# Run sums by destination on TensorE, edge count times b2 in PSUM, one semaphore clear per part

**Trace summary.** How to read it: one execution, slowest core, us unless ns; L and a number is a source line. 1 busy time by engine, 2 the same in 40 slices (tenths; PEclk the granted TensorE clock), 3 DMA queues, 4 the chain that set the end, 5 groups by cost and what they waited for, 6 DMA issues and landing times. The chain is left out here.

```text
span 3704.9 us, 40353 instructions
## 1 busy us (share of the span) xinstructions
PE 1344.4 (36%) x4314; PEld 798.9 (22%) x4314; DVE 2839.6 (77%) x13000; ACT 1808.6 (49%) x7178; POOL 2344.5 (63%) x2412
## 2 busy tenths in 40 slices
PE   0011220002553545555510354677772441222221
PEld 0000000001223532222200122455551110222220
DVE  7875673735996977999969798587884888777775
ACT  0001222302882226888850487488884882355553
POOL 7765763766775527777740577377775771477776
PEclk9997555556777877777755677788885555555555
DMA  2213331024544633444411444344442441333331
GB/s 59 64 49 95 128 121 27 1 75 140 157 142 139 194 117 113 130 131 130 131 38 82 160 155 133 107 147 146 146 131 91 156 156 36 58 77 73 73 73 47
DMA packets 210231, 391.48 MB, mean 106 GB/s; under 512 B 52155, under 2 KB 133233, under 8 KB 208318
## 3 DMA queue, kind: packets, MB, share of 16 engines
q1 hardware_dynamic: 130270, 241.94, 18.8%
q0 software_dynamic: 77952, 140.46, 16.4%
q10 hardware_dynamic: 1888, 7.89, 0.6%
HBM read 216.57 MB, written 176.55 MB: 106 GB/s over the span
## 5 line engine op out<-in xcount | busy, mean ns | idle before, releaser
L1383 POOL DMA_INDIRECT big<-sums,s_dstart_i x392 | 374.9, 956 | 267.6 <-issue 135.9
L2519 POOL DMA_INDIRECT v_y<-mixed,dst_start_i x196 | 188.2, 960 | 156.7 <-POOLq L970 91.4
L2212 POOL DMA_INDIRECT out_rows<-g_result,s_scatter x196 | 206.9, 1056 | 91.7 <-issue 56.5
L906 POOL DMA_INDIRECT gd_ring<-in_x,dst_gather x196 | 185.7, 948 | 99.1 <-issue 55.2
L2212 POOL DMA_INDIRECT out_rows<-v_result,d_scatter x196 | 196.2, 1001 | 77.0 <-issue 57.3
L1318 POOL DMA_INDIRECT back<-record,edge_of x196 | 190.1, 970 | 84.7 <-issue 55.2
L2254 POOL DMA_INDIRECT big<-mixed_m,src_start_i x196 | 187.2, 955 | 74.4 <-issue 59.4
L612 POOL DMA_INDIRECT big<-in_x,src_gather x196 | 190.8, 973 | 67.5 <-issue 61.2
L1072 POOL DMA_INDIRECT big<-hidden,src_start_i x196 | 187.7, 958 | 66.9 <-issue 58.5
L1075 POOL DMA_INDIRECT aj<-hidden_aj,dst_start_i x196 | 188.1, 960 | 59.7 <-issue 59.1
L1841 ACT ACTIVATE zn_below<-psum 125x512 f32<-125x512 f32 (+1 forms) x108 | 49.0, 526 | 348.1 <-PE psum L1894 343.8
(11 more groups left out here) (601 smaller groups left out, 6776.0 us busy)
## 6 DMA issues: line engine op xcount, KB each, us to landing
sums<-big SPq DMA_DIRECT2D x14, 1848.0 KB, 5.9
zc_x<-in_x SPq DMA_DIRECT2D x38, 625.0 KB
out_rows<-zc_result SPq DMA_DIRECT2D x38, 625.0 KB
zn_x<-in_x SPq DMA_DIRECT2D x36, 625.0 KB
out_rows<-zn_result SPq DMA_DIRECT2D x36, 625.0 KB
hidden<-h_hid SPq DMA_DIRECT2D x28, 462.0 KB
x_dst<-gd_ring SPq DMA_DIRECT2D x28, 448.0 KB, 2.5
hr_keys<-sorted_keys SPq DMA_DIRECT2D x28, 448.0 KB
```

What stands on the lines that cost most here:

```text
L906: gp.indirect_dma_start(out=ring[:, t % RING, :], out_offset=None, in_=B["x"], in_offset=bass.IndirectOffsetOnAxis(ap=B["dst_gather"][:, t ...
L1383: gp.indirect_dma_start(out=big[:, t, :], out_offset=None, in_=B["sums"][layer], in_offset=bass.IndirectOffsetOnAxis(ap=B["s_dstart_i"][:, ...
L2212: gp.indirect_dma_start(out=B["out"], out_offset=bass.IndirectOffsetOnAxis(ap=B[name][:, t:t + 1], axis=0), in_=result[c % 2][:, g, :], in ...
L2519: gp.indirect_dma_start(out=ys[c % 2][:, g, :], out_offset=None, in_=B["mixed"], in_offset=bass.IndirectOffsetOnAxis(ap=B["dst_start_i"][: ...
```

**Starting point.**

| what | value |
|---|---|
| median of 3 runs | 3712.22 us (3710.36 to 3714.82) |
| the profiled execution | 3706.64 us, span 3704.9 us |
| DVE busy | 2839.6 us (77%) |
| POOL busy | 2344.5 us (63%) |
| ACT busy | 1808.6 us (49%) |
| PE busy | 1344.4 us (36%) |
| mean granted TensorE clock | 0.682 |

**Task.**

```python
def _L1_gnn_ref(H, edge_index, edge_attr, W1, b1, W2, b2, gamma, beta):
    src, dst = (edge_index[0], edge_index[1])
    Hj = H[src]
    feat = jnp.concatenate([Hj, edge_attr], axis=-1)
    h = jax.nn.gelu(feat @ W1 + b1, approximate=False)
    m = h @ W2 + b2
    agg = jax.ops.segment_sum(m, dst, num_segments=H.shape[0])
    x = H + agg
    mu = jnp.mean(x, axis=-1, keepdims=True)
    var = jnp.mean((x - mu) ** 2, axis=-1, keepdims=True)
    return (x - mu) * jax.lax.rsqrt(var + EPS) * gamma + beta
...
x = _layernorm(x + _L0_gnn_ref(x, edge_index, ...), axis=-1)
x = _layernorm(x + _L1_gnn_ref(x, edge_index, edge_attr_3, ...), axis=-1)
```

**Modification.** Part `su` and its scans are dropped. The edges of parts `u` and `v` are laid out by tiles of 128 consecutive edges (edge 128 t + p at partition p, column t). In `v`, `RunSums` compares the 128 keys of a tile with each other (`picks`, VectorE) and multiplies the edge rows by the resulting 0/1 matrix on TensorE (`sums`); the same matrix times b2 goes into the PSUM bank ahead of the product by W2. Runs that cross tiles are mended in a 29th chunk, `FIXED`, of two columns of 98 rows. A new class `Targets` in part `m0` makes the keys, starts, heads and counts by tiles, with DMAs on ScalarE's queue. 24 record gathers move from `se0` to `m0`. A part's semaphores go to the clear in one list.

```diff
-SHARES = (24, 126, 46)
+SHARES = (48, 102, 46)
...
 def semaphore(nc, ctx, name):
     handle = nc.alloc_semaphore(name)
-    ctx.callback(nc.clear_and_free_semaphores, [handle])
+    ctx.taken.append(handle)
     return handle
 def phase(nc):
     ctx = ExitStack()
+    ctx.taken = []
     ctx.callback(nc.all_engine_barrier, sem_only=True)
+    ctx.callback(nc.clear_and_free_semaphores, ctx.taken)
     return ctx
...
+class Targets:
+    def send_keys(self, act):
+        act.dma_start(keys[1:EP + 1].rearrange("(p t) -> p t", t=T), B["dst_key"][:, :]).then_inc(self.keys_kept, 16)
...
+        act.wait_ge(self.spread, 1)
+        act.dma_start(B["d_counts"].rearrange("(p t) -> p t", t=T), self.count[:, :]).then_inc(self.counts_kept, 16)
...
+    def counts(self, dve):
+        v.tensor_tensor_scan(count[:, ::-1], q["next"][:, ::-1], B["ex"][:, ::-1], 0.0, ALU.mult, ALU.add).then_inc(self.counted, 1)
+        dve.wait_ge(self.from_later, 1)
...
+        propagate(dve, nc, B, "d", fin, count[:, :], self.count, B["ai2_s"], self.sent, self.came, 1, 5)
...
 class RunSums:
     def picks(self, dve, c, pair, slot):
...
+            else:
+                ins = self.nc.vector.tensor_scalar(out, keys, self.key_t[:, at], None, ALU.is_equal)
...
-    running_sums(nc, B, "d", None, "su_")
     with phase(nc) as ctx:
...
                 if second:
-                    dve.wait_ge(fixed, c)
                     dve.wait_ge(product, c)
-                    for g, o in enumerate(bank_rows(ps, 2)):
-                        ins = vec.scalar_tensor_tensor(out=z[other][:, g, :], in0=rows_["mb2"][:, :],
-                                                       scalar=full[other][:, g, 129:130], in1=o, op0=ALU.mult, op1=ALU.add)
-                    ins.then_inc(counted, 1)
...
-                        ins = vec.scalar_tensor_tensor(out=z[other][:, g, :], in0=z[other][:, g, :], scalar=1.0,
+                        ins = vec.scalar_tensor_tensor(out=z[other][:, g, :], in0=moved[g], scalar=1.0,
                                                        in1=ys[other][:, g, :], op0=ALU.mult, op1=ALU.add,
                                                        accum_out=total[:, g:g + 1])
                     fin.after(ins)
+                    dve.sem_inc(counted, 1)
...
-                        ins = fix_step(nc, B, "d", full[slot][:, g, :], c * G + g, extra)
+                    runs.picks(dve, c, pair, slot)
...
-            turns(dve, C, 3, body, [(fin, 5)])
+            turns(dve, C + 1, 3, body, [(fin, 5)])
...
-                    ins = nc.tensor.transpose(o, full[slot][:, g, 0:D], B["ident"][:, :])
+                    runs.sums(pe, c, slot, bank_rows(ps, 0))
...
                 pe.wait_ge(counted, c)
-                for g, o in enumerate(bank_rows(ps, 2)):
-                    ins = nc.tensor.matmul(o, flipped[:, g * D:g * D + D], B["m2s"][:, :], start=True, stop=True)
+                for g, o in enumerate(bank_rows(ps, 2)[0:tiles(c)]):
+                    if tiles(c) == G:
+                        nc.tensor.matmul(o, runs.pick[slot][:, g, :], rows_["mb2"][:, :], start=True, stop=False)
+                    ins = nc.tensor.matmul(o, flipped[:, g * D:g * D + D], B["m2s"][:, :], start=tiles(c) != G, stop=True)
...
-            table = B["x_dst"].rearrange("(p t) d -> p t d", t=T)
+            table = B["x_dst"].rearrange("(t p) d -> p t d", p=P)
...
+            gp.wait_ge(done, C + 1)
+            scatter_fixed(gp, B["out"], B["d_fix_out"], lambda a: result[0][0:TH, a, :], fixed)
```

More of the change, by code:

```diff
@@ L935, in _, with propagate @@
             sp.wait_ge(stored, 16)
-def propagate(dve, nc, B, o, fin, values, out, spare, sent, came, turn):
+def propagate(dve, nc, B, o, fin, values, out, spare, sent, came, turn, bank=None):
     q = B["orders"][o]
@@ L1099, in conv_edges @@
         crossings = Crossings(nc, ctx, B) if layer == 0 else None
+        targets = Targets(nc, ctx, B, crossings) if layer == 0 else None
         block = ctx.enter_context(nc.Block())
@@ L1160, in _ @@
                 crossings.tensor_turn(pe)
+                targets.tensor_turn(pe)
         @block.scalar
         def _(act):
+            if layer == 0:
+                targets.send_keys(act)
             act.wait_ge(shifted, 1)
             nc.scalar.activation(ex[:, :], tmp[3][:, :], ACT.Exp).then_inc(exp_up, 1)
+            if layer == 0:
+                targets.send_counts(act)
     running_sums(nc, B, "d", ex, f"se{layer}_", (lambda inner: Records(nc, inner, B, 1)) if layer == 0 else None)
@@ L1301, in tensor_turn, with __init__, sb, by_tiles @@
                                            self.B["ident"][0:TH, 0:TH])
+        ins.then_inc(self.turned, 1)
+class Targets:
+    def __init__(self, nc, ctx, B, crossings):
+        self.nc, self.B = nc, B
+        self.place, self.earlier = crossings.place, crossings.earlier
+        self.own, self.counted, self.from_later, self.sent, self.came, self.spread = (
+            semaphore(nc, ctx, "t_" + n) for n in ("own", "counted", "from_later", "sent", "came", "spread"))
+        self.keys_kept, self.places_kept, self.starts_in, self.keys_in, self.ends_in, self.last_up, self.last_kept = (
+            semaphore(nc, ctx, "t_" + n) for n in ("keys_kept", "places_kept", "starts_in", "keys_in", "ends_in", "last_up",
+                                                   "last_kept"))
+        self.last_in, self.counts_kept, self.counts_in, self.floats_up, self.turned, self.over_up, self.over_kept = (
+            semaphore(nc, ctx, "t_" + n) for n in ("last_in", "counts_kept", "counts_in", "floats_up", "turned", "over_up",
+                                                   "over_kept"))
+        def sb(n, shape, dt=F32):
+            return ctx.enter_context(nc.sbuf_tensor("t_" + n, shape, dt))
+        self.starts_i = [sb(f"starts_i{n}", [TH, FIXED, P], I32) for n in range(2)]
+        self.by_tile = [sb(f"by_tile{n}", [TH, FIXED, P]) for n in range(4)]
+        self.count = sb("count", [P, T])
+        self.first, self.last, self.start, self.owns, self.out = (
+            sb(n, [TH, FIXED]) for n in ("first", "last", "start", "owns", "out"))
+        self.last_row, self.over = sb("last_row", [TH, T]), sb("over", [TH, FIXED, T])
+        self.heads = sb("heads", [P, T])
+    def by_tiles(self, flat):
+        return flat.rearrange("(a p r) -> p a r", a=FIXED, r=P)
+    def send_keys(self, act):
+        B, keys = self.B, self.B["d_keys"]
+        act.dma_start(keys[0:1].rearrange("(p t) -> p t", p=1), B["front"][:, :]).then_inc(self.keys_kept, 16)
+        act.dma_start(keys[1:EP + 1].rearrange("(p t) -> p t", t=T), B["dst_key"][:, :]).then_inc(self.keys_kept, 16)
+        act.dma_start(B["d_places"].rearrange("(p t) -> p t", t=T), B["orders"]["d"]["start"][:, :]).then_inc(self.places_kept, 16)
+        for dest, source in zip(self.starts_i, (B["starts_src"], B["starts_dst"])):
+            act.dma_start(dest[:, :, :], self.by_tiles(source[0:EP])).then_inc(self.starts_in, 16)
+        act.dma_start(B["d_fix_start"][0:TH, :], self.by_tiles(B["starts_dst"][0:EP])[:, :, P - 1],
+                      allow_slow_non_contiguous=True).then_inc(self.ends_in, 16)
+        act.wait_ge(self.keys_kept, 32)
+        act.dma_start(self.last[:, :], self.by_tiles(keys[1:EP + 1])[:, :, P - 1], allow_slow_non_contiguous=True)\
+           .then_inc(self.last_up, 16)
+        act.dma_start(self.first[:, :], self.by_tiles(keys[1:EP + 1])[:, :, 0], allow_slow_non_contiguous=True)\
+           .then_inc(self.ends_in, 16)
+        act.dma_start(self.by_tile[2][:, :, :], self.by_tiles(keys[1:EP + 1])).then_inc(self.keys_in, 16)
+        act.dma_start(self.by_tile[3][:, :, :], self.by_tiles(keys[0:EP])).then_inc(self.keys_in, 16)
+        act.wait_ge(self.places_kept, 16)
+        act.dma_start(self.start[:, :], self.by_tiles(B["d_places"])[:, :, P - 1], allow_slow_non_contiguous=True)\
+           .then_inc(self.ends_in, 16)
+        act.wait_ge(self.last_up, 16)
+        act.dma_start(B["d_tile_last"].rearrange("(a p) -> p a", p=TH), self.last[:, :],
+                      allow_slow_non_contiguous=True).then_inc(self.last_kept, 16)
+        act.wait_ge(self.spread, 1)
+        act.dma_start(B["d_counts"].rearrange("(p t) -> p t", t=T), self.count[:, :]).then_inc(self.counts_kept, 16)
+        act.wait_ge(self.last_kept, 16)
+        act.dma_start(self.last_row[:, :], B["d_tile_last"].rearrange("(a t) -> a t", a=1).to_broadcast([TH, T]))\
+           .then_inc(self.last_in, 16)
+    def send_counts(self, act):
+        B = self.B
+        act.wait_ge(self.counts_kept, 16)
+        act.wait_ge(self.over_up, 2)
+        act.dma_start(B["d_fix_count"][0:TH, :], self.by_tiles(B["d_counts"])[:, :, P - 1],
+                      allow_slow_non_contiguous=True).then_inc(self.counts_in, 16)
+        act.dma_start(B["d_over_tiles"], self.over[:, :, :]).then_inc(self.over_kept, 16)
+        act.wait_ge(self.counts_in, 16)
+        act.wait_ge(self.over_kept, 16)
```

(130 more changed lines are left out.)

121 lines of the change are left out of this document (72 added, 49 removed).

**Forecast.** VectorE's scans were taken to bound the dropped part and GpSimd's indirect DMAs the last part. 3712 less 69.5 for scans, less 82 for clears, plus 8 for the 29th chunk gave 3568 us, between 3543 and 3620 us.

**After the run.** The kernel now needs 2.4% less time.

The changed kernel takes 3620.49 us (median of 3, 3620.41 to 3624.35) against 3712.22 us before: a ratio of 0.9756, 95% interval 0.9734 to 0.9778, or 91.7 us. The forecast was 3568 us, a gain of 144.

A forecast was written before the change was run, and what follows sets the result against it.

The forecast's parts named there:

- The dropped scans save 69.5 us: Between edge part and last part: only VectorE works, 260 scans take about 67 us, with carry and barrier about 69.5 us.
- The last part is bounded by GpSimd's indirect DMAs: Last part: 388 indirect DMAs and idle time before them fill 522 of 535 us; VectorE and TensorE changes cost nearly nothing.
- The slower end that was feared: Last part: clears stay and W2's product, waiting for PSUM, lengthens 28 chunks from 18 to 21.5 us; about 3755 us.
- The 29th chunk costs 8 us: End of the last part: four more indirect DMAs and one more landing, estimated at 8 us.
- The clears go for 82 us: Between parts: some 380 semaphores cleared while every engine waits cost 88 us; one short clear per part saves about 82.
- 12 us, or 0.23 us per semaphore: Hand-over behind the part with 51 semaphores: 2811.4 to 2825.3 us, less about 2 us landing, was taken as clearing.
- The second gap that I took as agreement: Hand-over behind the part with five semaphores: 1.16 us, again taken as 0.23 us per semaphore.
- Moving 24 gathers from the second to the first of three parts changes nothing: Record gather parts: GpSimd issues the 24 gathers either way, and they should hide the first layer's new work; no change.
- The two other ends: Whole kernel: about 3655 us if a list is cleared one by one; about 3755 us if chunks also lengthen.

**Why the prediction was right about the gain and wrong about its size.**

The gain of 91.7 us has two causes that add up. Clearing the semaphores of a part in one list is worth 52.0 us: with one clear per semaphore put back, the changed kernel took 3672.5 instead of 3620.5 us. The sums on TensorE are worth the other 39.4 us against the kernel before: they drop the part of scans, in which only VectorE worked, and leaving that part out took 67.6 us off the kernel before; some 28 us of it are lost again elsewhere, above all in longer hand-overs behind the moved gathers, at the start of the last part and in the source-ordered part.

- *The dropped scans save 69.5 us.* Right: the kernel before without them was 67.6 us faster, and GpSimd's wait ahead of the last part fell from 91.4 to 23.6 us.
- *The last part is bounded by GpSimd's indirect DMAs, so VectorE's fewer steps and TensorE's added work count for nothing there.* Right for the running chunks: 475.9 us from first to last scatter, 474.2 before, and 475.9 us also with the product by b2 taken out. The slower end that was feared, each chunk lengthened from 18 to 21.5 us, did not come. Wrong for the start of the part, where the pipeline is still empty: the first scatter came 61.7 us after the first gather instead of 52.5, because VectorE waits for twice as many matmuls, most of them at the lower clock (5.7 us in the first chunk against 1.83 for half of them at the higher). Without the product by b2 it came after 50.6 us. That the added TensorE work costs nothing was taken from the full pipeline alone.
- *The 29th chunk costs 8 us.* About right: 4.5 us for its two scatters and their wait, and at most 1.7 us more ahead of them.
- *The clears go for 82 us.* This is the step that failed most: "12 us, or 0.23 us per semaphore". The mechanism was right, and the size was off: a clear costs 0.134 us, and the term is worth 52.0 us, measured both ways (48.9 us for 364 clears taken out of the kernel before, 52.0 us for 389 put back into the changed one; an interval of 6 us is 0.02 us per clear, so the third digit is luck). I had charged the whole gap between two parts, less 2 us for a DMA's landing, to the clears. In the kernel before with one clear per part, 8.1 of that gap of 15.0 us stay. The second gap that I took as agreement, 1.16 us with five semaphores, became 0.67 us with one: 0.12 us for each clear and 0.5 us of something else, in a hand-over with no DMA to wait for. That two gaps of different kinds gave one quotient was chance. Of the 8.1 us that stay, I put 2.25 down to a landing, an estimate from the end of the last part, where GpSimd stood idle 2.25 us for its scatters to land. The Trainium skill, in "DMA: Bandwidth & Descriptors", section "Anatomy of one DMA — SWDGE (gpsimd) path", puts about 2 us of fixed cost on each such DMA, most of it the receipt of the last write. The trace agrees, with that 2.25 us. Some 1.2 us of the 8.1 were another wait, for VectorE; what the rest is, no run here shows.
- *Moving 24 gathers from the second to the first of three parts changes nothing.* Wrong: with the old split the changed kernel took 3610.9 us, 9.6 us less. The sum of issue times is the same, but the hand-overs behind the two parts grew with the move, from 5.1 to 7.3 us and from 4.3 to 11.3 us, for a reason that the traces do not show. Nor was there much to hide: with the old split the three parts took 205.1 us with the new work and 203.4 us without it.
- *Not in the sum:* the source-ordered part took 484.6 to 486.6 us in every kernel with the change and 477.5 to 479.7 us in those without, by longer waits for scatters to land. With the new tensors placed elsewhere in the list of tensors it still took 484.6 us. The cause is open.
- *The two other ends.* Two sums of the forecast are a few us off by its own terms: with the clears unchanged, 3712 - 69.5 + 8 is 3650.5 and not 3655 us, and 28 chunks longer by 3.5 us make that 3748.5 and not 3755 us. Neither end came: with one clear per semaphore put back the changed kernel took 3672.5 us.

From 3568 to 3620 us are 52 us: 30 from the clears (82 forecast, 52.0 measured), 9.6 from the moved gathers, 7 to 9 from the start of the last part and 7 to 9 from the source-ordered part; a few us of other parts stand against them.

**What to carry to other kernels.**

A fixed cost per item is found from several hand-overs with very different counts and the same kind of ending, by the slope; a single gap divided by its count puts everything unknown into the item. Work that vanishes behind the bounding engine in the steady state is paid in full while a pipeline fills, so a chain's first turns are to be costed apart. Moving work between parts that all belong to one engine is not free: the hand-overs at the ends of the parts can change with it, and these have to be measured too.

**What the runs showed that I had not expected.**

A hand-over between two parts that ends with scatters costs 7.6 us of GpSimd's time even with one clear and one barrier; a landing, 2.25 us where it stands alone, is the smaller part of it. The semaphores cleared one by one while all engines wait had cost 1.3% of the whole kernel (48.9 of 3711.9 us). TensorE's fourteen products in the last part's first chunk ran mostly at a granted clock of 0.50 and took 5.7 us, where seven at 1.00 took 1.83: the start of a part cost more than the number of matmuls says. And the fastest of the kernels run here is the changed one with the old split of the gathers, at 3610.9 us.
